# Chunked linear-memory attention on eight cores: a new periodic order for all engines, fixed PSUM regions, a later state update, and q projected by features

### What does this kernel compute?

```python
def t_step(M, kv):                       # one token of a chunk
    Mk = einsum('bhde,bhe->bhd', M, k_t)
    return M - alpha * Mk k_t^T + beta * v_t k_t^T
def chunk_step(M, qkv):                  # a chunk of 64 tokens, 16 heads of 64
    scores = where(mask, -inf, qi @ ki.T * scale)
    chunk_out = softmax(scores) @ vi + 0.1 * (qi @ M)
    M = scan(t_step, M, (ki, vi))
    return M, chunk_out
x = x + attention(layernorm(x)) @ Wo.T   # q, k, v = xn @ W.T, k normalised by head
x = x + mixture_ffn(layernorm(x))        # the later phase, not touched here
```

### What does the change do?

- q is projected by features: blocks of wq are the stationary operand and the normalised input streams, in 64 matmuls of 128 columns instead of 16 of 512, so the result is already transposed. The tile q_tm, eight TensorE transposes (`q_turn`) and a VectorE copy go away; ScalarE copies straight into `q_fm`.
- PSUM tenants: powers A1 and A4 go to psY (A1's successors in psX), the M update from psY to psW, H stays in psY.
- `queries`, `power_a(5)` and `values` move from the end of a step to the start of the next; `state_m` and `state_h` go later, `factor(0..3)` are spread anew; on TensorE large and small groups are interleaved otherwise.
- VectorE, ScalarE and GpSimd follow in a matching order: x statistics, their gathering and the normalisation are split and spread, both x1 halves sit between the factors, and the scaled keys on GpSimd come after the state scaling.

```diff
         def act(s):
             def q_half(i, hf):
                 s.wait_ge(s_pq, 2 * i + hf + 1)
-                if i > 0:
-                    s.wait_ge(s_tq, i)
-                s.copy(q_tm[:, hf * 512:hf * 512 + 512], (psD0, psD1)[hf][:, :]).then_inc(s_q, 1)
+                s.copy(q_fm[i % 3][:, hf * 512:hf * 512 + 512], (psD0, psD1)[hf][:, :]).then_inc(s_q, 1)
...
         def pe(t):
             def q_part(i, hf, lo, hi):
-                for kc in range(lo, hi):
-                    ins = t.matmul((psD0, psD1)[hf][:, :], xn_fm[i % 2][:, kc * 128:(kc + 1) * 128],
-                                   wq_sb[:, kc * 1024 + hf * 512:kc * 1024 + hf * 512 + 512],
-                                   start=(kc == 0), stop=(kc == 7))
+                for oc in range(lo, hi):
+                    col = hf * 512 + oc * 128
+                    for kc in range(8):
+                        ins = t.matmul((psD0, psD1)[hf][:, oc * 128:oc * 128 + 128],
+                                       wq_sb[:, kc * 1024 + col:kc * 1024 + col + 128],
+                                       xn_fm[i % 2][:, kc * 128:(kc + 1) * 128],
+                                       start=(kc == 0), stop=(kc == 7))
...
-            def q_turn(i):
-                t.wait_ge(s_q, 2 * i + 2)
-                for oc in range(8):
-                    ins = t.transpose(psT1[:, oc * 128:(oc + 1) * 128], q_tm[:, oc * 128:(oc + 1) * 128], ident_bf[:])
-                ins.then_inc(s_tq, 1)
...
             def power_b(u, k):
-                t.wait_ge(s_a, 4 * u + k)
-                power(u, k - 1, A, B, 64, s_pb)
+                if k == 1:
+                    if u > 0:
+                        t.wait_ge(s_ai, 6 * u)
+                elif k < 4:
+                    t.wait_ge(s_a, 4 * u + k)
+                power(u, k - 1, A, B, psX, 64, s_pb)
...
             def k_by_h(u):
                 t.wait_ge(s_ka, u + 1)
                 if u > 0:
                     t.wait_ge(s_h, u)
-                    t.wait_ge(s_m, u)
+                else:
+                    t.wait_ge(s_a, 4 * u + 1)
```

More of the change, by code:

```diff
@@ L261, in phase_a @@
         psXY = ps(pa, "psXY", [128, 2048])
-        psW = ps(pa, "psW", [128, 1024])
-        psX, psY = psXY[:, 0:1024], psXY[:, 1024:2048]
+        psWW = ps(pa, "psW", [128, 1024])
+        psX, psY, psW = psXY[:, 0:1024], psXY[:, 1024:2048], psWW[:, :]
         psT = psD0[:, :].bitcast(BF16)
-        psT1 = psD1[:, :].bitcast(BF16)
         gram_scores = psXY[:, :].rearrange("p (h b c) -> p h b c", b=2, c=64)
@@ L385, in pool @@
                 cast(u, 3)
+                if i < NT:
+                    g.wait_ge(s_rk, 2 * i + 2)
+                    g.tensor_tensor(heads(k_tm[i % 3][:, :]), heads(kraw[:, :]),
+                                    rk[:, :].unsqueeze(2).broadcast_to([128, 16, 64]), ALU.mult).then_inc(s_ktm, 1)
                 cast(u, 4)
@@ L402, in act, with ln_first, ln_second, power_a @@
         def act(s):
-            def ln_steps(t):
+            def ln_first(t):
                 s.wait_ge(s_stat, 3 * t + 3)
                 s.activation(rstd[:, 0:1], mv[:, 1:2], AF.Ln, bias=cst[:, 0:1]).then_inc(s_ln, 1)
+            def ln_second(t):
                 s.wait_ge(s_ln, 2 * t + 1)
                 s.activation(rstd[:, 1:2], rstd[:, 0:1], AF.Exp, scale=-0.5).then_inc(s_ln, 1)
-            def power_a(u, k):
+            def power_a(u, k, src):
                 s.wait_ge(s_pa, 5 * u + k)
-                s.copy(A[k][:], psX).then_inc(s_a, 1)
+                s.copy(A[k][:], src).then_inc(s_a, 1)
             def power_b(u, k):
@@ L436, in o_copy @@
                        psY.rearrange("p (s a c) -> p s a c", s=2, a=8)).then_inc(s_o, 1)
+            s.wait_ge(s_prep, 2)
+            ln_first(0)
+            ln_second(0)
             for i in range(-1, NT + 3):
@@ L447, in act @@
                 if solve:
-                    power_a(u, 1)
+                    power_a(u, 1, psY)
+                    power_b(u, 1)
                 if proj:
@@ L451, in act @@
                 if solve:
-                    power_b(u, 1)
+                    power_a(u, 2, psX)
                 if proj:
@@ L455, in act @@
                 if solve:
-                    power_a(u, 2)
                     power_b(u, 2)
                 if proj:
+                    v_half(i, 1)
                     s.wait_ge(s_kmax, i + 1)
                     s.activation(rk[:], kss[:], AF.Ln).then_inc(s_rk, 1)
+                if solve:
+                    power_a(u, 3, psX)
+                if proj:
                     s.wait_ge(s_rk, 2 * i + 1)
                     s.activation(rk[:], rk[:], AF.Exp, scale=-0.5).then_inc(s_rk, 1)
-                    v_half(i, 1)
-                if solve:
-                    power_a(u, 3)
+                if i + 2 < NT:
+                    ln_first(i + 2)
                 if proj:
@@ L476, in act @@
                     s.activation(rden[:], psY, AF.Ln).then_inc(s_lden, 1)
+                if i + 2 < NT:
+                    ln_second(i + 2)
+                if attend:
                     s.wait_ge(s_lden, u + 1)
@@ L489, in act @@
                 if solve:
-                    power_a(u, 4)
+                    power_a(u, 4, psY)
                     power_b(u, 4)
@@ L496, in pe, with k_part @@
         def pe(t):
-            def k_half(i, hf):
-                if hf == 0:
+            def k_part(i, hf, lo, hi):
+                if lo == 0 and hf == 0:
                     t.wait_ge(s_xfm, i + 1)
-                    if i > 0:
+                    if i > 3:
+                        t.wait_ge(s_x1, 2 * (i - 4) + 1)
+                    elif i > 0:
                         t.wait_ge(s_kfm, i)
+                if lo == 0 and hf == 1:
                     if i > 3:
[L503 to L509, removed]
+                        t.wait_ge(s_x1, 2 * (i - 4) + 2)
+                    elif i > 0:
+                        t.wait_ge(s_q, 2 * i)
+                for kc in range(lo, hi):
                     ins = t.matmul((psD0, psD1)[hf][:, :], xn_fm[i % 2][:, kc * 128:(kc + 1) * 128],
@@ L512, in k_half @@
                                    start=(kc == 0), stop=(kc == 7))
-                ins.then_inc(s_pk, 1)
+                if hi == 8:
+                    ins.then_inc(s_pk, 1)
             def v_part(i, hf, lo, hi):
@@ L534, in q_part @@
             def q_part(i, hf, lo, hi):
[L535 to L540, removed]
-                for kc in range(lo, hi):
-                    ins = t.matmul((psD0, psD1)[hf][:, :], xn_fm[i % 2][:, kc * 128:(kc + 1) * 128],
-                                   wq_sb[:, kc * 1024 + hf * 512:kc * 1024 + hf * 512 + 512],
-                                   start=(kc == 0), stop=(kc == 7))
-                if hi == 8:
+                if lo == 0:
+                    if hf == 1:
+                        t.wait_ge(s_v, 2 * i + 2)
+                    elif i + 1 < NT:
+                        t.wait_ge(s_xfm, i + 2)
+                    else:
+                        t.wait_ge(s_v, 2 * i + 1)
+                for oc in range(lo, hi):
[5 more added lines that the diff above has]
+                                       start=(kc == 0), stop=(kc == 7))
+                if hi == 4:
                     ins.then_inc(s_pq, 1)
@@ L555, in k_turn, with wo_half @@
                 ins.then_inc(s_tk, 1)
-            def q_turn(i):
-                t.wait_ge(s_q, 2 * i + 2)
-                for oc in range(8):
-                    ins = t.transpose(psT1[:, oc * 128:(oc + 1) * 128], q_tm[:, oc * 128:(oc + 1) * 128], ident_bf[:])
-                ins.then_inc(s_tq, 1)
[L564 to L570, removed]
+            def wo_half(e, hf):
+                t.wait_ge(s_o, e + 1)
+                if hf == 0:
+                    t.wait_ge(s_kfm, min(e + 4, NT))
+                    if e + 3 >= NT:
+                        t.wait_ge(s_x1, 2 * (e - 1) + 1)
+                else:
+                    t.wait_ge(s_q, 2 * min(e + 4, NT))
+                    if e + 3 >= NT:
+                        t.wait_ge(s_x1, 2 * (e - 1) + 2)
+                for oc in range(8):
                     ins = t.matmul((psD0, psD1)[hf][:, :], o_fm[:, oc * 128:(oc + 1) * 128],
@@ L573, in wo_part @@
                                    start=(oc == 0), stop=(oc == 7))
-                if hi == 8:
-                    ins.then_inc(s_pwo, 1)
+                ins.then_inc(s_pwo, 1)
             def gram_and_scores(j):
                 t.wait_ge(s_ka, j + 1)
-                t.wait_ge(s_qfm, j + 1)
+                t.wait_ge(s_q, 2 * j + 2)
                 if j > 0:
@@ L591, in gram_and_scores, with power @@
                 ins.then_inc(s_pg, 1)
[L593 removed]
+            def power(u, k, left, right, dst, width, s_done):
                 for h in range(NH):
@@ L608, in power_a @@
                     if u > 0:
-                        t.wait_ge(s_ai, 6 * u)
-                else:
+                        t.wait_ge(s_o, u)
```

(173 more changed lines are left out.)

34 lines of the change are left out of this document (1 added, 33 removed).

### Where does the old version spend its time?

How to read it: one execution, slowest core, us unless ns; L and a number is a source line. 1 busy time by engine, 2 the same in 40 slices (tenths; PEclk the granted TensorE clock), 3 DMA queues, 4 the chain that set the end, 5 groups by cost and what they waited for, 6 DMA issues and landing times. The chain is left out here.

```text
span 1380.6 us, 66842 instructions; the slowest of 8 cores (1367.5 to 1380.6 us)
## 1 busy us (share of the span) xinstructions
PE 1148.1 (83%) x28256; PEld 688.3 (50%) x28256; DVE 964.8 (70%) x1373; ACT 800.6 (58%) x1178; POOL 668.1 (48%) x564
## 2 busy tenths in 40 slices
PE   1579988989898988889998988887587779877898
PEld 0245555555555555455555555554254566544665
DVE  3167777677776767777777777775577587795776
ACT  1155556555565555565555655555259776488775
POOL 4167666776667666667667677675211000011000
PEclk9799999999999999999999999996759799887999
DMA  9822222222222222222222222113233665661847
GB/s 163 148 45 46 48 47 50 53 49 48 46 51 52 49 43 48 46 50 53 47 50 48 49 53 49 28 29 76 45 119 112 199 201 188 197 199 47 292 135 234
DMA packets 75152, 122.00 MB, mean 88 GB/s; under 512 B 13408, under 2 KB 38000, under 8 KB 74864
## 3 DMA queue, kind: packets, MB, share of 16 engines
q1 hardware_dynamic: 48128, 92.30, 21.7%
q0 software_dynamic: 26736, 25.44, 13.6%
HBM read 117.93 MB, written 41.94 MB: 116 GB/s over the span
## 5 line engine op out<-in xcount | busy, mean ns | idle before, releaser
L846 DVE CAST W<-psW 128x1024 bf16<-128x1024 f32 x155 | 189.2, 1221 | 109.1 <-PE psW L633 109.0
L415 ACT CAST B<-psXY 128x1024 bf16<-128x1024 f32 x124 | 125.8, 1015 | 70.4 <-PE psXY L599 70.4
L1125 POOL TENSOR_TENSOR psel<-permT_sb,gmask_sb 128x256 bf16<-128x256 bf16 x32 | 20.1, 628 | 254.3 <-DVE permT_sb L1357 221.1
L542 PE MATMUL psD<-wq_sb,xnf 128*128 128x512 bf16 x512 | 128.8, 386 | 12.9 <-DMA wq_sb<-wqT 8.2
L510 PE MATMUL psD<-wk_sb,xnf 128*128 128x512 bf16 x512 | 126.2, 391 | 15.8 <-DMA wk_sb<-wkT 12.5
L519 PE MATMUL psD<-wv_sb,xnf 128*128 128x512 bf16 x512 | 128.3, 385 | 12.1 <-DMA wv_sb<-wvT 12.0
L571 PE MATMUL psD<-wo_sb,o_fm 128*128 128x512 bf16 x512 | 131.4, 391 | 5.8 <-ACT o_fm L435 3.9
L411 ACT CAST A<-psXY 128x1024 bf16<-128x1024 f32 x124 | 125.8, 1015 | 16.9 <-PE psXY L599 16.5
L842 DVE TENSOR_TENSOR AI<-A,eye 128x1024 bf16<-128x1024 bf16 x155 | 127.2, 836 | 2.4 <-ACT A L411 1.9
L376 POOL TENSOR_TENSOR kt<-kraw,rk 128x1024 bf16<-128x1024 f32 x32 | 60.9, 1902 | 133.7 <-ACT rk L462 133.7
L1138 ACT CAST R<-P 128x1024 bf16<-128x1024 f32 (+1 forms) x128 | 109.9, 905 | 11.3 <-PE P L1217 9.4
(11 more groups left out here) (142 smaller groups left out, 2586.5 us busy)
## 6 DMA issues: line engine op xcount, KB each, us to landing
out<-ring SPq DMA_DIRECT2D x64, 256.0 KB, 3.4
ring<-f1d SPq DMA_DIRECT2D x56, 256.0 KB, 4.0
ring<-f2d SPq DMA_DIRECT2D x56, 256.0 KB, 4.7
xy<-x SPq DMA_DIRECT2D x68, 128.0 KB, 2.4
f1d<-f1w POOLq DMA_DIRECT2D x128, 64.0 KB, 2.6
f2d<-f2w POOLq DMA_DIRECT2D x128, 64.0 KB, 2.7
x1d<-x1b SPq DMA_DIRECT2D x64, 128.0 KB, 2.3
xy<-x1d SPq DMA_DIRECT2D x32, 256.0 KB, 3.2
```

Of the source, the lines that this page charges most:

```text
L415: s.copy(B[k][:], psX).then_inc(s_b, 1)
L542: ins = t.matmul((psD0, psD1)[hf][:, :], xn_fm[i % 2][:, kc * 128:(kc + 1) * 128], wq_sb[:, kc * 1024 + hf * 512:kc * 1024 + hf * 512 + 51 ...
L846: v.tensor_copy((Wf if k == 5 else W[k % 2])[:], psW[:, 0:1024]).then_inc(s_w, 1)
```

### How long did it take before?

| | before |
|---|---|
| time, median of three runs | 1379.86 us |
| span of the profiled execution (slowest core) | 1380.6 us |
| spans of the eight cores | 1367.5 to 1380.6 us |
| TensorE busy | 1148.1 us (83%) |
| VectorE busy | 964.8 us (70%) |
| ScalarE busy | 800.6 us (58%) |
| GpSimd busy | 668.1 us (48%) |

### Did it help?

New time over old: 1.0599, so slower.

The new kernel took 1463.6 us (median of four runs, 1461.05 to 1464.26) against 1380.47 us before: a ratio of 1.0599, interval 1.0577 to 1.0621. It is slower by 83 us, where 58 us less were forecast.

The account below looks back on a forecast made before the run. TensorE was taken to set the pace in attention: 1.8 us less idle plus 0.5 us of transposes less 0.3 us for q, about 2.0 us a step over 29 full steps, 58 us less: 1322 us, range 1290 to 1362 us.

Parts of the forecast that it names:

- idle time of TensorE down from 3.1 to 1.3 us: Attention step: new order and PSUM tenants put nearly every TensorE wait under a projection, saving 1.8 us a step.
- no transposes of q (0.5 us): Attention step on TensorE: the transposes of q, 0.46 us a step, go for good, with a VectorE copy.
- q matmuls slower by 0.3 us: q projection: 64 matmuls at 58 ns take 3.7 us, 4.2 us at 65 ns, against twice 1.89 us; 0.3 us charged.
- with these durations: Walk through the new attention step with the old trace's durations: nearly every TensorE wait falls under a projection.
- The way to the other side: VectorE's single order: a late GpSimd or ScalarE result delays a factor copy, 0.6 us more a step, 1397 us; slower 0.08.
- a gain of 0.2 us: q by features, per step: transposes saved, 0.5 us, less 0.3 us for slower q matmuls.
- The waits for the M update, the H update and the logarithm that reads psY: TensorE waits from psY tenants: k_by_h 0.8 us, state_m 0.4 us, scores 0.6 us; nearly all to fall under projections.

Follow-up runs that it names:

- the run with both edits: New kernel with AI[4] added from TensorE's result in PSUM and GpSimd's mask of PT waiting for xn_tm, against the kernel before: 1364.9 us, ratio 0.9882.

### Why was the prediction wrong?

**What was forecast.** 1322 us, by a step shorter by 2.0 us: idle time of TensorE down from 3.1 to 1.3 us, no transposes of q (0.5 us), q matmuls slower by 0.3 us. Measured: 1463.6 us against 1380.5 us, steps of 30.6 instead of 28.2 us, and idle time of TensorE of 5.7 us a step.

**The main cause: a wait that no data needed kept VectorE and GpSimd apart, and the change removed it.** VectorE adds the identity to A[4] in SBUF, in 0.68 us when nothing is beside it. GpSimd multiplies A, B and PT (the exponentials of the scores) by their masks, 2.1 us each. Before, the mask of PT waited until AI[4] was made. In the new kernel the three masks follow each other without that pause, and the addition, which falls into them, took 5.1 to 7.3 us in 30 of 31 chunks; TensorE idled 104.1 us in the run for it. With that one wait put back in the new kernel the time was 1392.3 us: 71 of the 83 us. With it taken out of the kernel before, the time rose from 1377.8 to 1447.7 us. With the mask of PT held back until the normalisation behind AI[4] was written too, the new kernel took 1372.7 us, less than the kernel before: with this second collision gone too, nothing of the loss is left, and it lay neither in the new order of TensorE nor in the q matmuls.

**What they collide on.** Where AI[4] was added from TensorE's result in PSUM, the addition took 1.21 us beside the same masks, and a cast from PSUM keeps its 1.23 us. What stretches is the addition with both inputs in SBUF, and the normalisation from SBUF to SBUF (0.80 us alone, 3.9 us on average in the run that took AI[4] from PSUM). The Trainium skill, page "SBUF — State Buffer", section "Who interferes with whom", says that a VectorE instruction with two SBUF inputs contends with a GpSimd instruction that reads SBUF, that the port pair they share is an exclusive lock, and that the order of issue decides who blocks. The trace agrees for the addition. For the normalisation, with one SBUF input beside its scalars, the page says so only of two-port modes; no row tells which mode it ran in, so the reason there is not shown. The trace does not agree that one block lasts for one instruction: the addition outlasted two or three GpSimd instructions, with DMA issues of 0.54 us between them. In the step shown it ended only beside the scaling of the keys at 418.42, which was 0.47 us longer for it (2.38 for 1.91 us); 27 additions for AI[4] in that trace ended 0.62 to 0.64 us behind the start of this scaling.

**The step that failed.** The forecast took TensorE's idle time from 3.1 to 1.3 us a step by walking through the new order "with these durations", and counted VectorE and GpSimd each by its own busy time, as if the two could overlap freely. It gave the removed wait no term. The lengths of instructions in the old trace hold only because GpSimd pauses there for AI[4] (38.9 us of such waits on the page of the kernel before). Beside the masks the 0.68 us became 5.1 to 7.3 us, and the idle time 5.7 us. The way to the other side that it named, a late GpSimd or ScalarE result that delays a factor copy, was not the one either: what came late was VectorE's own instruction, stretched by GpSimd's and waiting for no semaphore. Its 1397 us was too mild.

**The clock adds to it.** Before TensorE's stop of 3.9 us the granted clock was 1.00; from 420.50 to 423.50, behind it, it was 0.50, and 1.00 again from 424 us. Seven recorded k matmuls took 3.18 us there (an eighth may be missing from the record), where eight take 1.9 us. From 300 to 900 us, with 18 waits for AI of 1.7 to 4.7 us, the mean was 0.93, and 0.99 once the wait was back. This was not in the forecast.

**The second thing missing: the supply of instructions.** With the mask of PT held back behind the normalisation and AI[4] taken from PSUM the time was 1364.9 us, 15 us below the kernel before and 43 us above the forecast, with a step of 27.6 us where the forecast had 28.3 - 2.0 = 26.3 us. There the waits that the forecast wanted gone were gone: 6.3 of 600 us were waits for another engine, against 45.0 us before. But TensorE's unnamed stops were 63.9 us against 19.4 us, 2.9 instead of 0.9 us a step. The forecast counted the idle time as waits alone and had no term for these. They come after multiples of about 124 matmuls, each with its load, and all 67 over 0.3 us end 1.2 to 1.7 us after a block of instructions landed, so it is the delivery of instructions that makes them. The Trainium skill, page "Runtime: NRT & Kernel Launch", section "Instruction fetch mechanics", has instructions refilled in blocks of 256, mostly hidden. The first agrees with the 124 pairs and with 3.95 MB / 241 = 16.4 KB a fetch; the second does not hold for this stretch. Why the blocks come late, and how much of it is the order, stays open.

**What q by features costs.** With q by 512 columns again in that kernel (48 matmuls fewer a step, q left untransposed) the time was 1349.0 us and the stops 53.9 us. So q by features costs about 0.7 us a step there (27.6 to 26.9 us), some 0.5 us of it in stops; the 0.5 us of the transposes, which it saves, goes against that. That leaves a loss of about 0.2 us, an estimate, where the forecast had a gain of 0.2 us.

**What was right.** The waits for the M update, the H update and the logarithm that reads psY did vanish. The q matmuls themselves took 1.96 us for 32, against 1.89 us for eight of 512 columns, near the term of 0.3 us a step. And the new order is slightly better once the engines are kept apart: 1372.7 us with nothing but one wait added, ratio 0.9947 (0.9925 to 0.9969).

### What carries over to other kernels?

Before removing a wait that no data asks for, look at what each engine runs on the other side of it: in these traces VectorE instructions from SBUF to SBUF ran up to some ten times as long beside a chain of GpSimd instructions, and someone waited for them. Read durations from a trace as valid only beside the neighbours they had there; a minimum or median of 0.68 us with a maximum of some 7 us in one group is the sign. Where TensorE runs long rows of small matmuls, count its instructions as well as its columns: stops in the midst of a group, at a fixed count of instructions, are the sign.

### What did the hardware show that was not expected?

- A blocked VectorE instruction does not get its turn at every gap of GpSimd: gaps of 0.50 and 0.49 us, in which GpSimd issued a DMA, passed by at 412.68 and 415.31 in the step shown. Where nothing but the DMA issue followed the mask of B (the wait put back), the addition ended 0.56 us behind that mask, in all 30 cases, so the gaps may be just too short; this was not tested. Why the scaling of the keys lets it in and the masks do not is open.
- An addition that began 0.17 us before the mask of PT by the trace's times (415.33 against 415.50) was blocked by it all the same. The VectorE instruction before it is recorded until 415.42, so the real lead may be less.
- TensorE can stop for 2.4 us in the midst of a group because its next instructions have not arrived. In the run with both edits such stops came after 125 matmuls at the least count, often after two to five times as many, and behind the one at 408.37 the clock was low: eight wo matmuls took 2.98 us instead of 1.89 us, at a granted clock of 0.62 on average from 408.3 to 412.5 us.
